# Rebuilding the weights of chunk 0: four 32-lane pieces split at once, then spread over the lanes by TensorE and ScalarE

**Profiler page.** One profiled execution on the slowest core, in us unless ns is written; L12 is line 12 of the kernel. 1 busy time (PEld: TensorE's weight loads), 2 busy tenths in 40 slices (PEclk: granted clock), 3 DMA queues, 4 the chain that ended last, 5 costly groups with the idle time before them and its releaser, 6 DMA issues.

```text
span 732.8 us, 15551 instructions
## 1 busy us (share of the span) xinstructions
PE 671.1 (92%) x6272; PEld 496.5 (68%) x6272; DVE 593.0 (81%) x608; ACT 221.0 (30%) x484; POOL 489.5 (67%) x516
## 2 busy tenths in 40 slices
PE   6576779899999999989999999989999899999998
PEld 5453556567776777667776677667776677677775
DVE  6688988878887888878887788868887788867884
ACT  5545624123411414123321414222331224111101
POOL 5777777777767777677767777577757777675000
PEclk9778999999999999999999999999999999999999
DMA  7433342562436433563436434454336434352210
GB/s 202 101 80 103 81 157 59 151 171 72 131 99 180 110 105 102 144 164 85 130 88 170 118 105 114 121 159 112 86 98 173 135 90 140 96 154 68 73 44 1
DMA packets 78055, 83.79 MB, mean 114 GB/s; under 512 B 16648, under 2 KB 62480, under 8 KB 77984
## 3 DMA queue, kind: packets, MB, share of 16 engines
q1 hardware_dynamic: 59200, 66.87, 29.1%
q0 software_dynamic: 16384, 8.42, 8.0%
q10 hardware_dynamic: 2400, 7.51, 3.7%
HBM read 64.31 MB, written 18.42 MB: 113 GB/s over the span
## 4 chain that ended last, share of the span: by engine, by line
PE 57%; DVE 14%; DMA 14%; issue 8%; SPq 6%; ACT 1%; ACTq 0%; DVEq 0%
PE t_ps L467 21%; PE z_ps L481 20%; DMA s_rows<-HL 10%; DVE prod L767 9%; PE mlp_ps L503 7%; SPq L321 5%; PE hot_ps L430 4%; DMA S<-s_rows 3%; DVE W L731 2%; DVE picked L753 2%; PE mlp_ps L450 1%; PE turn_ps L413 1%; PE mlp_ps L518 1%; PE hot_ps L518 1%; DVE HL L736 1%
## 5 line engine op out<-in xcount | busy, mean ns | idle before, releaser
L390 POOL DMA_INDIRECT E<-in_tbl,idx x512 | 489.3, 956 | 181.8 <-issue 153.6
L767 DVE TENSOR_TENSOR prod<-t_ps,X 128x1024 f32<-128x1024 f32 (+1 forms) x440 | 507.3, 1173 | 118.2 <-PE t_ps L467 96.6
L467 PE MATMUL t_ps<-S,W 128*128 128x256 f32 x1680 | 287.1, 302 | 37.5 <-DVE prod L767 25.0
L467 PEld LDWEIGHTS t_ps<-S,W 128*128 128x128 f32 x1680 | 227.2, 192 | 97.0 <-DVE prod L767 47.9
L481 PE MATMUL z_ps<-prod,picks 128*32 128x256 f32 x3360 | 216.9, 388 | 0.1
L481 PEld LDWEIGHTS z_ps<-prod,picks 128*32 128x32 f32 x3360 | 104.7, 111 | 73.6 <-issue 4.7
L503 PE MATMUL mlp_ps<-z,stage 128*128 128x256 f32 x392 | 96.0, 381 | 0.0
L503 PEld LDWEIGHTS mlp_ps<-z,stage 128*128 128x128 f32 x392 | 70.3, 191 | 7.1
L652 ACT ACTIVATE z<-z_ps 128x256 f32<-128x256 f32 x48 | 18.4, 384 | 187.8 <-PE z_ps L481 187.8
L622 ACT ACTIVATE X<-turn_ps 128x256 f32<-128x256 f32 x80 | 30.5, 382 | 130.5 <-PE turn_ps L416 122.2
L645 ACT ACTIVATE apart<-qp,cols 128x256 f16<-128x256 f16 x112 | 50.8, 504 | 2.4
(11 more groups left out here) (48 smaller groups left out, 208.2 us busy)
## 6 DMA issues: line engine op xcount, KB each, us to landing
S<-s_rows SPq DMA_DIRECT2D x280, 128.0 KB
s_rows<-HL SPq DMA_DIRECT2D x70, 256.0 KB
E<-in_tbl,idx POOLq DMA_INDIRECT x512
qp<-qp_rows SPq DMA_DIRECT2D x28, 256.0 KB
stage<-in_m ACTq DMA_DIRECT2D x26, 240.0 KB, 3.7
stage<-in_w SPq DMA_DIRECT2D x1, 1792.0 KB, 7.9
z<-in_hot ACTq DMA_DIRECT2D x2, 512.0 KB, 5.5
dense<-in_dense SPq DMA_DIRECT2D x8, 128.0 KB, 3.3
```

Of the source, the lines that this page charges most:

```text
L390: pool.indirect_dma_start(out=E[:, e % E_RING, bt, s * EMB:(s + 1) * EMB], out_offset=None, in_=tables[f], in_offset=bass.IndirectOffsetOn ...
L467: last = pe.matmul(t_ps[:, (g + par) % 2, a, :], W[:, end - P:end], S[:, slot, a, :], start=True, stop=True)
L767: nc.vector.tensor_tensor(prod[:, g % PROD_RING, 0:size, :], t_ps[:, (g + par) % 2, 0:size, :], X[:, x_slot(m, par), :].unsqueeze(1).broad ...
```

**Timings so far.**

- median of 3 runs: 734.94 us (734.88 to 740.91)
- profiled execution: time, span: 734.6 us, 732.8 us
- TensorE matmul busy: 671.1 us (92%)
- VectorE busy: 593.0 us (81%)
- GpSimd busy: 489.5 us (67%)
- ScalarE busy: 221.0 us (30%)
- mean granted clock of TensorE: 0.977
- first multiply of chunk 0 starts: 30.4 us
- gathers: first starts; busy in 140 to 160 us: 6.7 us; 15.12 us, 17 of them

**Reference program.**

```python
e = stack([tbl_f[ids[:, f]] for f in range(40)], axis=1)            # 2048 x 40 x 32
iidx, jidx = triu_indices(40, k=1)                                  # 780 pairs
z = einsum('bpd,pde,bpe->bp', e[:, iidx], bilinear_matrices, e[:, jidx])
h = concatenate([z, dense_ctx], axis=1)                             # 2048 x 796
h = maximum(h @ W_top1 + b_top1, 0)                                 # 512
h = maximum(h @ W_top2 + b_top2, 0)                                 # 256
y = h @ W_top3
```

**Modification.**

`W` is now made from 15 loads ("quads") of 128 lanes by 416 columns, each with four different pieces of 13 pairs on 32 lanes each; the matrices lie in DRAM once and no longer four times. ScalarE takes the head of a quad and VectorE its tail, both on all lanes, in two scratch buffers each. For each of the 60 pieces two matmuls with selecting weights (`wrep`) then place heads and tails in one bank (`hot_ps`), and a ScalarE copy brings it to `W`. The pieces are dealt to steps by `W_SPREAD`. The way into chunk 0 is put in another order: the turning and spreading of blocks 1 and 2 goes into its steps 1 and 2, masks of small tables are built two at a time, and two pieces are spread ahead of the first step. Sums of chunk 0 come in bursts of two steps and not of four. In later chunks the loads of the ids of the small tables (`load_qp`) are issued after the load of `S` of block 4 and not before it. What chunks 1 to 7 compute is as before.

```diff
-PIECE = 30
+PIECE = 13
 PIECES = len(PAIRS) // PIECE
+QUADS = PIECES // PER
 RAW = PIECE * EMB
 RAW_RING = 8
-RAW_LEAD = 3
+RAW_LEAD = 4
...
+FIRST_BURST = 2
...
-SPLIT_START = 6
-SPLIT_AFTER = [0] * NG
-for g in (1, 3, 5, 6, 7, 8, 9, 9, 10, 11, 12, 13, 15, 16, 18, 19, 21, 23, 25, 28):
-    SPLIT_AFTER[g] += 1
-SPLIT_BY = [SPLIT_START + sum(SPLIT_AFTER[:g]) for g in range(NG)]
-assert all(SPLIT_BY[g] >= pieces_of_tile(g, members(g)[-1]) for g in range(NG))
-assert SPLIT_BY[-1] + SPLIT_AFTER[-1] == PIECES
+
+SPREAD_START = 2
+W_SPREAD = {step: 2 - step % 2 for step in range(19)} | {22: 2, 23: 2} | {step: 2 for step in range(27, 37)} | {42: 2, 46: 2, 47: 1}
+assert SPREAD_START + sum(W_SPREAD.values()) == PIECES
+SPREAD_BY = [SPREAD_START + sum(W_SPREAD.get(at, 0) for at in range(step)) for step in range(NG)]
...
+def next_quad(n):
+
+    return n // PER + 1 if n % PER == 1 and n // PER + 1 < QUADS else None
...
-FIRST_TURN_STEP = {3: 3, 4: 7, 5: 12, 6: 18, 7: 25, 8: 33, 9: 37}
-SPREAD_AFTER = {at + part + 1: (n, part) for n, at in {2: -1, **FIRST_TURN_STEP}.items() for part in range(2)}
+FIRST_TURN_STEP = {1: 1, 2: 2, 3: 3, 4: 7, 5: 12, 6: 18, 7: 25, 8: 33, 9: 37}
+SPREAD_AFTER = {at + part + 1: (n, part) for n, at in FIRST_TURN_STEP.items() if n > HOT for part in range(2)}
...
+SPREAD_BESIDE = {FIRST_TURN_STEP[n]: n for n in range(1, HOT + 1)}
...
-        half = [slice(s * (P // 2), (s + 1) * (P // 2)) for s in range(2)]
-        raw = [stage[half[s % 2], s // 2 * RAW:(s // 2 + 1) * RAW] for s in range(RAW_RING)]
-        assert RAW_RING // 2 * RAW <= ZT * HID1 + H1T * HID2
+        raw = [stage[:, slot * RAW:(slot + 1) * RAW] for slot in range(RAW_RING)]
+        assert RAW_RING * RAW <= ZT * HID1 + H1T * HID2
+        heads = [S[:, S_RING - 1, :, :].rearrange("p a b -> p (a b)")[:, WREP:WREP + RAW], W[:, WCOLS - 3 * RAW:WCOLS - 2 * RAW]]
+        low = [W[:, WCOLS - RAW:], W[:, WCOLS - 2 * RAW:WCOLS - RAW]]
...
+                    load_s(c, 4)
                     if not last:
                         load_qp(c + 1, 0)
                         load_qp(c + 1, 1)
-                    load_s(c, 4)
...
-                bank = z_ps if n < HOT else mlp_ps
+                bank = t_ps[:, 1, 2 * part:2 * part + 2, :].rearrange("p a b -> p (a b)") if n < HOT else mlp_ps
                 pe.wait_ge(tails, n + 1)
-                if n or part:
+                if n == 0:
+                    pe.wait_ge(rep_made, 1)
+                elif n < HOT:
+                    pe.wait_ge(s_made, 2 * (n - 1) + part + 1)
+                else:
                     pe.wait_ge(s_made, 2 * n + part)
-                else:
-                    pe.wait_ge(rep_made, 1)
                 for a in range(2):
                     for h in range(2):
-                        last = pe.matmul(bank[:, a * CHUNK:(a + 1) * CHUNK], rep[:, 2 * part + a, h, :], HL[:, n % HL_RING, h, :],
+                        at = (PER - 1 - 2 * part - a) * P + (1 - h) * EMB
+                        last = pe.matmul(bank[:, a * CHUNK:(a + 1) * CHUNK], rep[:, at:at + P], HL[:, n % HL_RING, h, :],
                                          start=(h == 0), stop=(h == 1))
                 last.then_inc(s_spread, 1)
+
+            def spread_piece(n, pairs):
+                k, p = n // PER, n % PER
+                pe.wait_ge(weights_split, k + 1)
+                pe.wait_ge(masked, pairs)
+                if n > 0:
+                    pe.wait_ge(w_made, n)
+                else:
+                    pe.wait_ge(wrep_made, 1)
+                for h, part in enumerate((heads[k % 2], low[k % 2])):
+                    at = (PER - 1 - p) * P + 2 * (1 - h) * EMB
+                    last = pe.matmul(hot_ps[:, 0:RAW], wrep[:, at:at + P], part, start=(h == 0), stop=(h == 1))
+                last.then_inc(w_spread, 1)
...
+                    if first and step in SPREAD_BESIDE and SPREAD_BESIDE[step] < HOT:
+                        for part in range(2):
+                            spread_rows(SPREAD_BESIDE[step], part)
                     if step in LOOK_UP_STEP and not last:
+                        if first:
+                            pe.wait_ge(w_made, SPREAD_BY[step])
                         look_up(c + 1, LOOK_UP_STEP[step])
                     transform(c, step, par, first)
+                    if first and W_SPREAD.get(step, 0) > 1:
+                        spread_piece(pieces_at(step)[0], mask_of(1, pairs_by(step)))
+                    if first and step in SPREAD_BESIDE and SPREAD_BESIDE[step] >= HOT:
+                        for part in range(2):
+                            spread_rows(SPREAD_BESIDE[step], part)
                     if first and step in SPREAD_AFTER:
                         spread_rows(*SPREAD_AFTER[step])
                     if not first:
...
                     if step == 1 and not first:
                         for g in range(NG // BURST * BURST, NG):
                             sum_pairs(c - 1, g, False)
-                    if step % BURST == 1 and step > BURST:
-                        for g in range(step - BURST - 1, step - 1):
+                    burst = FIRST_BURST if first else BURST
+                    if step % burst == 1 and step > burst:
+                        for g in range(step - burst - 1, step - 1):
                             sum_pairs(c, g, first)
+                    if first and W_SPREAD.get(step, 0):
+                        spread_piece(pieces_at(step)[-1], mask_of(1, pairs_by(step)))
...
-            for b in range(HOT):
-                if b > 0:
-                    pe.wait_ge(oh_built, b * PER)
-                spread_ids(b, 0, q_spread)
-                if b > 0:
-                    pe.wait_ge(ways_kept, b)
-                spread_ids(b, 1, way_spread)
-                if b > 0:
-                    pe.wait_ge(consts_in, 2 * FULL)
-                    turn(0, b - 1, first=True)
-                pe.wait_ge(hot_split, b + 1)
-                for f in range(b * PER, (b + 1) * PER):
-                    look_up(0, f, first=True)
+            for w, done in enumerate((q_spread, way_spread)):
+                spread_ids(0, w, done)
+            pe.wait_ge(hot_split, 1)
+            for f in range(2):
+                look_up(0, f, first=True)
+            spread_ids(1, 1, way_spread)
+            for f in range(2, PER):
+                look_up(0, f, first=True)
+            spread_ids(1, 0, q_spread)
+            pe.wait_ge(picks_in, FULL)
+            turn(0, 0, first=True)
+            pe.wait_ge(hot_split, 2)
+            for f in range(PER, PER + 2):
+                look_up(0, f, first=True)
             for part in range(2):
                 spread_rows(0, part)
-            turn(0, 1)
-            for part in range(2):
-                spread_rows(1, part)
-            turn(0, HOT)
+            for f in range(PER + 2, 2 * PER):
+                look_up(0, f, first=True)
+            for n in range(SPREAD_START):
+                spread_piece(n, 3)
+            pe.wait_ge(ident_in, FULL)
...
-                if n + RAW_LEAD < PIECES:
-                    load_piece(n + RAW_LEAD)
+                if n + RAW_LEAD < QUADS:
+                    load_quad(n + RAW_LEAD)
                 act.wait_ge(raw_in[s], (n // RAW_RING + 1) * FULL)
-                nc.scalar.activation(W[half[s % 2], EMB + n * RAW:EMB + (n + 1) * RAW], raw[s], ACT.Copy).then_inc(heads_split, 1)
+                nc.scalar.activation(heads[n % 2], raw[s], ACT.Copy).then_inc(heads_split, 1)
+
+            def keep_piece(n):
+                act.wait_ge(w_spread, n + 1)
+                nc.scalar.activation(W[:, EMB + n * RAW:EMB + (n + 1) * RAW], hot_ps[:, 0:RAW], ACT.Copy).then_inc(w_made, 1)
+                if next_quad(n) is not None:
+                    split_heads(next_quad(n))
...
-            for n in range(RAW_LEAD):
-                load_piece(n)
+            load_quad(0)
             hot_head(0)
+            load_quad(1)
             keep_ways(0)
+            load_quad(2)
             hot_head(1)
+            load_quad(3)
             split_heads(0)
             keep_ways(1)
             act.wait_ge(cols_in, FULL)
             act.wait_ge(rep_in, FULL)
-            nc.scalar.activation(S[:, S_RING - 1, :, :].rearrange("p a b -> p (a b)"), rep_raw, ACT.Copy).then_inc(rep_made, 1)
-            for n in range(HOT):
-                split_heads(2 * n + 1)
-                keep_turned(0, n, 0)
-                split_heads(2 * n + 2)
-                for part in range(2):
-                    keep_spread(n, part)
-            keep_turned(0, HOT, 0)
-            split_heads(SPLIT_START - 1)
+            nc.scalar.activation(rep, rep_raw, ACT.Copy).then_inc(rep_made, 1)
+            act.wait_ge(wrep_in, FULL)
+            nc.scalar.activation(wrep, wrep_raw, ACT.Copy).then_inc(wrep_made, 1)
+            keep_turned(0, 0, 0)
+            for part in range(2):
+                keep_spread(0, part)
+            for n in range(SPREAD_START):
```

(155 more changed lines are left out.)

**Outcome.** The kernel now needs 3.3% more time.

The changed kernel took 760.39 us (median of 4 runs) against 736.09 us of the kernel before beside it: ratio 1.0329, 95% interval 1.0288 to 1.0369, so slower by 3.3%. The profiled execution has a span of 758.1 us, 25.3 us more than before.

The account below looks back on a forecast made before the run. TensorE was to bound chunk 0: 79 us plus 25 plus 3 less some 8 makes 99, ending near 122 us against 132. With 3 us from later id loads, 735 - 10 - 3 = 722 us, range 710 to 733.

Parts of the forecast that it names:

- the later loads of ids: Loading S of block 4 ahead of the ids takes back part of TensorE's 10.0 us of waits for S; counted as 3.
- VectorE's relief: VectorE's 25 subtractions for W become 15 of about 0.5 us each, so some 21 us leave VectorE.
- TensorE's work: In chunk 0, 120 one-hot matmuls of 416 columns add 23 to 30 us; some 8 us come off for a higher clock.
- Few bubbles fit beside it: In chunk 0 TensorE becomes the bound with 99 us of work, leaving little idle time, so the chunk ends near 122 us.
- the chain of matmul pair and copy: ScalarE's 60 copies alternate with the matmuls through one bank, near 1.2 us a piece, which fits in a 2 us step.
- the steps with two pieces: Steps 27 to 36 of chunk 0 become about 2.3 us long where they took 1.4.
- The way out named for a slower result: Clock near 0.8, each piece waits for the copy before, 1.7 us apiece: 744 us; slower by over 1% got 0.10.
- The way in: Before chunk 0, 5 to 6 us of VectorE's savings fall ahead of the first multiply: 23 us in place of 30.4.

**Why the prediction was wrong.**

The forecast was 722 us (range 710 to 733): a gain of about 10 us in chunk 0 and of 3 from the later loads of ids. The kernel took 760.39 against 736.09 us.

**The main cause.** TensorE places each of the 60 pieces in one PSUM bank, and its in-order stream stands still until ScalarE has copied the piece before out of that bank. This hand-over costs about 25 us: with the same matmuls and copies, but the copies reading SBUF so that nothing waits for the bank, chunk 1 began at 136.5 us and not at 161.8, and the kernel took 734.72 us (0.9929 of the kernel before, against 1.0329). With two banks taken by turns and nothing left out it took 745.49 us. The matmuls' own work costs 14 us more (720.54 us with them left out). Against that stands what else the change brought, an earlier first step and the relief of VectorE together, 16 us (chunk 1 began at 122.8 us without the matmuls, at 139.1 before the change). In the start of chunk 1: -16.3 + 13.7 + 25.3 = +22.7 us.

**VectorE's relief: right.** The forecast took 21 us off VectorE; it became 22 us less busy over the span (570.9 against 593.0), and its multiplies no longer set the pace (0.8 us of TensorE's waits from 30 to 132 us, where it was 15.2). Without the spreading matmuls the kernel was 2.4% faster than before the change (720.54 against 738.67 us beside it).

**TensorE's work: right in size.** The forecast had 25 us for 120 matmuls of 416 columns, less about 8 for a higher clock. With the matmuls and without the hand-over the kernel took 14.2 us longer than with neither, where the forecast comes to 17. The clock did rise: the granted clock from 30 to 132 us was 0.88 before and 0.97 after.

**"Few bubbles fit beside it": the step that failed.** The forecast saw the chain of matmul pair and copy, put it at 1.2 us a piece, and then did not put it into the sum: chunk 0 was priced by TensorE's busy time, 99 us, as if other work always filled the waits. The windows from the first multiply of chunk 0 to that of chunk 1 (window, TensorE's matmuls, its weight loads, VectorE, ScalarE, GpSimd, granted clock, DMA share, GB/s) show what became of it; first before the change, then the changed kernel, then the one whose copies read SBUF:

```profile
30.40:139.10 108.70, 83.70 (x739) 59.57 (x740) 92.66 (x91) 50.16 (x88) 83.11 (x85) 0.89 0.35 96
24.00:161.80 137.80, 112.67 (x873) 76.94 (x874) 78.45 (x87) 67.07 (x147) 84.16 (x89) 0.95 0.25 63
23.40:136.50 113.10, 100.91 (x874) 75.03 (x873) 77.58 (x87) 66.03 (x146) 84.92 (x90) 0.98 0.29 78
```

TensorE stood idle for 25.1 us in the changed kernel, as long as before (25.0), and for 12.2 without the hand-over. The hand-over so costs about 13 us of idle time and 12 us of busy time. The second part is the same matmuls taking longer where they stop and start, and a slightly lower clock (0.95 against 0.98): a pair takes 0.59 to 0.63 us until ScalarE can start, but only 0.37 to 0.58 when other matmuls follow it. The work itself was priced about right: the forecast made 99 us of 79, and without the hand-over 83.7 us became 100.9. But even then 12 us of idle time were left, and that kernel was 0.7% faster than before and not the 1.8% forecast.

The chain measured 1.31 us a piece. What stands between two pieces is fixed by the order of the stream. Where nothing does, TensorE stood idle for 0.70 us; where a transform does (0.48 us), for 0.22 us; the next piece started 1.31 us after the one before in both cases. The forecast had the steps with two pieces at 2.3 us. The ten of them took 28.8 us, 2.9 each, against 16.0 before the change, 21.3 without the hand-over and 24.5 with two banks.

The Trainium skill, "Perfetto Trace Analysis", section "Tensor Engine Instruction (MATMUL, LD_WEIGHTS)", says that the end of a matmul is estimated by the profiler, and that its semaphore moves only after PSUM has acknowledged the last bytes. By that rule a reader of the bank starts later than the next matmul could, and the trace agrees in kind: 0.63 us in a chain with ScalarE, 0.37 to 0.58 in a stream of matmuls.

**The way out named for a slower result: right kind, wrong terms.** It had each piece wait for the copy before it, at 1.7 us a piece and a clock near 0.8, for 744 us. The waiting came, at 1.31 us and a clock of 0.97, and the kernel took 760.39 us all the same. The trace suggests why: the sums (1.0 us for two steps) and part of the other work stand in the queue between pieces and add to the chain. No run isolates this.

**The way in: no gain in the changed kernel.** The first multiply starts at 24.0 us (23 forecast, 30.4 before), but the second at 32.9 against 32.7: turning and spreading block 1 and the next pieces now stand between the two. Part of that is the hand-over again, with four pairs of matmuls one after the other from 21.6 to 26.6 us: with copies that read SBUF the second multiply started at 29.1 us, without the matmuls at 26.4. A start of a stage is not its pace.

**The later loads of ids: not 3 us.** Chunks 2 to 7 took 499.4 us by the trace and 500.6 before, a difference of 1.2 us. The same chunks, with the later loads, took 496.3 us with two banks and 500.9 without the hand-over, so single traces scatter by more than that, and no run isolates the loads: no gain from them is shown. Chunk 1 took 3.8 us longer than before (86.2 against 82.4). It was 84.8 both without the matmuls and without the hand-over, and 84.6 with two banks, so about 2.4 of these may come with something else in the change; what, stays open, and other chunks vary as much from trace to trace (the third 82.7 before, 85.3 without the hand-over).

**Smaller slips of reading.** The forecast took 132 us for the end of chunk 0; the last multiply of chunk 0 started at 137.9 us in the kernel before. It put steps 27 to 36 at 1.4 us before the change; they took 1.6. Neither changes the outcome.

**What to carry to other kernels.**

When work moves to an engine with an in-order queue that hands each result to another engine, price it twice: by the work that it adds, and by the round trip to the copy of the result before, less what the queue really holds between two of them. Here the work cost 14 us and the round trip 25. A second bank took 14.4 us of that back, by the start of chunk 1, though its other users then had to wait in turn; count such a bank before a piecewise transfer through PSUM is added to a kernel whose banks are all in use.

**What the runs showed of the hardware.**

A pair of accumulating fp32r matmuls of 416 columns, with new weights for each, costs TensorE's stream 0.37 to 0.58 us at full granted clock, and 0.59 to 0.63 us where ScalarE must follow it. ScalarE copies 128x416 in 0.52 us from PSUM (516 ns) and 0.54 from SBUF (544 ns). From the end of the copy to the start of the next matmul on the freed bank were 0.14 us, and 0.02 us from the modelled end of a matmul to the copy. Two matmuls and a copy that take turns on one bank so go round in 1.31 us.
